# A Mamba-2 layer with a ternary MLP in fp32 on one core: G and B transposed made once per group instead of once per half step

## The chip, the cores and the metric

One core of one Trainium2 chip runs the whole program. The metric is the device time of one execution in microseconds (us), the median of several runs; less is better.

## The reference

```python
x = L0_attn_hidden_states                                   # (1, 1024, 512), fp32
x = x + layernorm(mamba(layernorm(x)))
x = x + layernorm(ffn(layernorm(x)))                        # int8-like gated MLP, 1376 wide

def mamba(h):          # H = 128 heads of P = 64, G = 8 groups of N = 128 states, chunks of 128 tokens
    proj = h @ in_proj_w.T                                  # gate | x, B, C | dt
    hBC = silu(causal_conv4(hBC) + conv_b)                  # x, B and C
    dt = softplus(dt + dt_bias);  A = -exp(A_log)
    # per chunk c and head h (B and C are those of the head's group):
    Gm[l, s] = sum_n C[l, n] * B[s, n]
    L[l, s]  = exp(cumsum(A dt)[l] - cumsum(A dt)[s])  for s <= l, else 0
    Y_diag   = (Gm * L) @ (x * dt)
    state'   = exp(A_last) * state + B.T @ (decay * x * dt)
    Y_off    = (C @ state) * exp(cumsum(A dt))
    y = Y_diag + Y_off + D * x
    y = rmsnorm(y) * norm_w * silu(gate)
    return y @ out_proj_w.T
```

Gm and B depend on the group and the chunk alone; 16 heads share them.

## The kernel before, in words

The program has a prelude, the main part (`mamba`) and the MLP (`ffn`). The main part goes over 8 groups. Group 0 and group 7 are written out; groups 1 to 6 are the body of a loop (`Fori` in `groups`), which every engine runs for itself. A group is worked on in two **half steps** (`half` 0 and 1; hs = 2g + half, so even half steps are the first halves) of 8 heads each, and a half step in 8 chunks of 128 tokens; n = 16g + 8 half + c counts chunks over the whole program, 128 in all. The order of the instructions is written out by hand for each engine, and semaphores tie them together.

What TensorE does in chunk n, in this order:
- in chunks 0, 1, 3, 4, 6 a **unit** (`unit`): 24 products of 512 columns for 128 channels of the next half step's x, or of the next group's B and C. An fp32 product by the weights is three products of rounded high and low parts (`product`)
- `yoff`, C times the state (in chunks without a unit ahead of the next step, otherwise behind the gate)
- `z_transpose`: four transposes of the gated output of chunk n−1 to `p_tr`; it waits for xtok(n), because both use that bank
- `gate`: 12 products to `p_gate`; it waits for the copy gb(n), since `p_gate` and `p_bg` share a PSUM bank
- B transposed times xdec to `p_state`
- the head products, 8 pairs of the matrix lm with xdt (semaphore `ydiag`); they wait for the multiply (`mmat`) and for xdt
- `to_tokens(n+1)`: four transposes of x for the next chunk to `p_tr` (`xtr`), then G (one product of bc by bc) and B transposed (one transpose) to `p_bg` (`bg`). All of it waits for `zl` and `gate_silu`
- `project_out(n−1)`: 12 products to `p_out`

bc holds B and C of the current group, the same for both half steps; the next group's land in bc_next and are copied by VectorE in the last chunk of a group.

The decay matrices: cumulative sums of A dt lie in DRAM. SyncE loads those of 8 heads, broadcast to 128 partitions, into abc[c % 2] (512 KB, `load_abc`). GpSimd masks them in place (`mask`, line 422, writes −1e30 above the diagonal), ScalarE takes their exp with a bias per partition into lm[c % 2] (`decays`, line 544, 8 instructions; semaphore `lmat`), and VectorE multiplies by G (line 882, `mmat`). `mask(n+1)` and `decays(n+1)` are issued in chunk n, the multiply at the start of chunk n+1. `load_abc` for chunk n+2 stands in chunk n of SyncE's list, and waits for `lmat` of chunk n, after which abc[c % 2] is free. SyncE's queue also carries the unit weights (`load_unit`, issued when GpSimd has split the one before, `unit_l`), tables (`load_tabs`, chunk 1), w_gate (chunk 1, waits for `out_l`) and w_out (chunk 6, waits for `gate_l`).

ScalarE copies the transposed tokens to xtok and G and B to gb (`tok_copies`, lines 549 and 551). GpSimd makes xdec, xdt and xskip from xtok (lines 472, 476, 482). VectorE adds the conv taps of the unit (line 699), multiplies silu into the gate (line 902, `gate_silu`), adds up y and multiplies it by the gate (line 718, `z`).

lm and gb take 8 KB and 1 KB per partition. In the prelude lm also holds soft, a_dt and acs_t for the softplus and the cumulative sums.

Of the kernel before, what the change touches and what calls it, by code (L numbers as in the profile page):

```python
# [34 lines left out]
CHUNK = 128  # L35
# [86 lines left out]
def mamba(nc, sem, sb, o):  # L122
# [17 lines left out]
    with inner:  # L140
        def t(name, shape, dt=F32):
            return sb(inner, name, shape, dt)
# [14 lines left out]
        lm = [t(f"lm{i}", [128, HH, CHUNK]) for i in range(2)]  # L157
        gb = t("gb", [128, 2, 128])
# [15 lines left out]
        soft, a_dt = lm[0][:, :, :], lm[1][:, :, :]  # L174
# [12 lines left out]
        acs_t = lm[1][:, :, :].rearrange("p h l -> p (h l)").rearrange("p (c h) -> p c h", c=NCH)  # L187
# [96 lines left out]
        def _(sp):  # L284
# [54 lines left out]
            def group(g, first, last):  # L339
                for half in range(2):  # L340
                    for c in range(NCH):
                        n = 16 * g + 8 * half + c
                        hs = 2 * g + half
                        more = not (last and half)
                        if last and half == 1 and c == 0:
                            sp.wait_ge(sem["xtr"], n)
                            sp.dma_start(x1, x.rearrange("(c p) d -> p c d", p=128)).then_inc(sem["fin_x"], 16)
                        if last and half == 1 and c in (0, 1):
                            sp.wait_ge(sem["unit_l"], LAST_UNIT + 1 + c)
                            load_unit(LAST_UNIT + 1 + c, FFN_TILE + c)  # L350
                        if c == 1 and more:
                            if not (first and half == 0):
                                sp.wait_ge(sem["y"], n - 1)
                            load_tabs(1 - half, hs + 1)
                            sp.wait_ge(sem["out_l"], XT * (hs + 1))
                            sp.dma_start(raw[:, 0:KT * HC], w_gate[hs + 1, :, :]).then_inc(sem["raw_in"], 16)
                        if c == 6 and more:
                            sp.wait_ge(sem["gate_l"], KT * (hs + 2))
                            sp.dma_start(raw[:, :], w_out[hs + 1, :, :]).then_inc(sem["raw_in"], 16)
                        if c < 6 or more:  # L360
                            sp.wait_ge(sem["lmat"], n + 1)
                            g2, h2 = norm_half(g, half + (c + 2) // NCH)
                            load_abc(c % 2, (c + 2) % NCH, (2 * g2 + h2) * HH)
                        s = split_in(c, half, last)
                        if s is not None and not (last and s == (0, XT - 1)):
                            gs, hf = norm_half(g, s[0])
                            sp.wait_ge(sem["unit_l"], unit_no(gs, hf, s[1]) + 1)
                            g2, h2 = norm_half(gs, hf + (s[1] + 1) // (XT + 1))
                            load_unit(unit_no(g2, h2, (s[1] + 1) % (XT + 1)), unit_tile(g2, h2, (s[1] + 1) % (XT + 1)))
            groups(sp, group)  # L370
# [141 lines left out]
        def _(act):  # L512
# [26 lines left out]
            def decays(n, c, half, g):  # L539
# [3 lines left out]
                for h in range(HH):  # L543
                    last = act.activation(lm[c % 2][:, h, :], abc[c % 2][:, h, :], ACT.Exp, bias=tabs[half][:, 0, c, h:h + 1])  # L544
                last.then_inc(sem["lmat"], 1)

            def tok_copies(n):
                act.wait_ge(sem["xtr"], n + 1)
                act.activation(xtok[:, :], p_tr, ACT.Copy).then_inc(sem["xtok"], 1)  # L549
                act.wait_ge(sem["bg"], n + 1)  # L550
                act.activation(gb[:, :, :].rearrange("p a n -> p (a n)"), p_bg, ACT.Copy).then_inc(sem["gb"], 1)  # L551
# [75 lines left out]
            tok_copies(0)  # L627
# [3 lines left out]
            def group(g, first, last):  # L631
                for half in range(2):
                    for c in range(NCH):
# [36 lines left out]
                        if c < NCH - 1 or more:  # L670
                            g2, h2 = norm_half(g, half + (c + 1) // NCH)
                            if not start:
                                act.wait_ge(sem["ydiag"], n)
# [6 lines left out]
                        if c < NCH - 1 or more:  # L680
                            act.wait_ge(sem["xskip"], n + 1)
                            act.wait_ge(sem["mmat"], n + 1)
                            tok_copies(n + 1)
# [11 lines left out]
        def _(dve):  # L695
# [177 lines left out]
            def group(g, first, last):  # L873
                for half in range(2):
                    for c in range(NCH):
# [5 lines left out]
                        dve.wait_ge(sem["gb"], n + 1)  # L881
                        dve.tensor_tensor(lm[c % 2][:, :, :], lm[c % 2][:, :, :],  # L882
                                          gb[:, 0, :].unsqueeze(1).to_broadcast([128, HH, CHUNK]), ALU.mult
# [9 lines left out]
                        if c == 7 and half == 1 and not last:  # L893
                            dve.wait_ge(sem["bg"], n + 1)
# [57 lines left out]
        def _(pe):  # L952
# [35 lines left out]
            def to_tokens(n, c, par, copies):  # L988
# [4 lines left out]
                if copies is not None:  # L993
                    pe.wait_ge(sem["bc_copied"], copies)
                pe.matmul(p_bg[:, 0:128], bc[:, 0, sl], bc[:, 1, sl], start=True, stop=True)
                pe.transpose(p_bg[:, 128:256], bc[:, 0, sl], ident[:, :]).then_inc(sem["bg"], 1)
# [50 lines left out]
            def group(g, first, last):  # L1047
                for half in range(2):
                    for c in range(NCH):
# [7 lines left out]
                        def gate():  # L1057
                            if c == 0:
                                pe.wait_ge(sem["gate_l"], KT * (hs + 1))
                            pe.wait_ge(sem["gb"], n + 1)  # L1060
# [23 lines left out]
                        if c < NCH - 1:  # L1084
# [4 lines left out]
                            pe.matmul(p_state, gb[:, 1, :], xdec[:, :], start=True, stop=True).then_inc(sem["states"], 1)  # L1089
# [4 lines left out]
                        for h in range(HH):  # L1094
                            hc = slice(h * HEAD_P, (h + 1) * HEAD_P)
                            mm = pe.matmul(p_ydiag[:, hc], lm[c % 2][:, h, :], xdt[:, hc], start=True, stop=True)  # L1096
                        mm.then_inc(sem["ydiag"], 1)
                        if c < NCH - 1 or more:
# [4 lines left out]
                            pe.wait_ge(sem["gate_silu"], n + 1)  # L1103
# [278 lines left out]
```

## Time and profile before

| | us |
|---|---|
| median of 3 runs | 2038.61 |
| lowest, highest | 2036.47, 2040.30 |
| span of the profiled execution, first to last instruction | 2034.5 |
| its own run time | not listed apart; the runs lie 2.0 to 5.8 above the span |
| TensorE busy | 1929.3 (95%) |
| VectorE, GpSimd, ScalarE busy | 1530.5, 1148.2, 1005.2 |
| DMA engines, mean | 21% of the time, 72 GB/s |

The profile is of one execution. Start times count from the span's start. A TensorE row's duration overlaps the next one's; what a row costs in a full stream is the distance between starts. Where an engine was idle before an instruction, the row has that time and what ended it in brackets. TensorE's clock has two levels, 2.4 and 1.2 GHz, and is given as a share of the upper one.

### The profile page before, as it was taken

Reading aid. Unit: us, or ns where it says so; the run is one execution under the profiler, and the core shown is the slowest. Engines: PE = TensorE matmul, PEld = TensorE weight load, DVE = VectorE, ACT = ScalarE, POOL = GpSimd, SP = SyncE. Lnnn points to the kernel's source line nnn. Section 1 sums busy time; section 2 is a strip of 40 time slices with the busy share of each in tenths; the row PEclk is TensorE's granted clock in tenths of the full one; section 3 lists DMA queues with packets and bytes.
Section 4 is the critical chain, followed back from the end, with each engine's and each line's share of the span. In section 5 each row is a group of like instructions: output and inputs, shape, how many; then the busy total and the mean of one; then the engine's idle time right before and its main releaser. Section 6 shows DMA issues by size and latency. Waiting matters only on the chain. (4 is left out here: it accounts for less than half of the span.)

```text
span 2034.5 us, 30312 instructions
## 1 busy us (share of the span) xinstructions
PE 1929.3 (95%) x9704; PEld 1562.3 (77%) x9704; DVE 1530.5 (75%) x1847; ACT 1005.2 (49%) x2280; POOL 1148.2 (56%) x851
## 2 busy tenths in 40 slices
PE   6499999999999999999999999999999999998996
PEld 5378888888788878888788878887888788776885
DVE  7877787777687767778677757777776877796777
ACT  5355555454455545555545545554555555532431
POOL 3475647566555665665555645566557475742433
PEclk9799999999999999999999999999999999988998
DMA  2321212122122221221222112222112122201211
GB/s 102 110 100 69 86 67 83 63 76 78 46 74 71 73 83 67 79 72 68 67 78 76 60 55 73 81 73 79 67 68 81 63 92 67 89 21 42 73 46 42
DMA packets 55536, 145.63 MB, mean 72 GB/s; under 512 B 11841, under 2 KB 17089, under 8 KB 51266
## 3 DMA queue, kind: packets, MB, share of 16 engines
q1 hardware_dynamic: 55362, 143.46, 20.7%
q8 instruction: 91, 1.49, 0.3%
q14 instruction: 83, 0.68, 0.1%
HBM read 138.19 MB, written 5.25 MB: 71 GB/s over the span
## 5 line engine op out<-in xcount | busy, mean ns | idle before, releaser
L699 DVE SCALAR_TENSOR_TENSOR xch<-psum,cw,xch 128x1023 f32<-128x1023 f32 x180 | 229.7, 1276 | 240.1 <-ACT xch L522 240.0
L544 ACT ACTIVATE lm<-abc,tabs 128x128 f32<-128x128 f32 x1024 | 312.8, 388 | 42.1 <-POOL abc L422 37.3
L958 PE MATMUL psum<-xt_h,unit_wh 128*128 128x512 f32 x656 | 264.3, 403 | 39.9 <-issue 24.2
L476 POOL TENSOR_TENSOR xdt<-xtok,tabs 128x512 f32<-128x512 f32 x128 | 207.9, 1624 | 166.6 <-ACT xtok L549 166.6
L1096 PEld LDWEIGHTS psum<-xdt,lm 128*128 128x128 f32 x2048 | 249.8, 193 | 63.4 <-issue 52.3
L472 POOL TENSOR_TENSOR xdec<-xtok,tabs 128x512 f32<-128x512 f32 x112 | 149.5, 1335 | 248.5 <-ACT xtok L549 234.7
L958 PE MATMUL psum<-xt_l,unit_wh 128*128 128x512 f32 x656 | 261.5, 399 | 0.0
L958 PE MATMUL psum<-xt_h,unit_wl 128*128 128x512 f32 x656 | 260.9, 398 | 0.0
L1096 PE MATMUL psum<-xdt,lm 128*128 128x64 f32 x2048 | 244.7, 273 | 6.5 <-DVE lm L882 6.5
L882 DVE TENSOR_TENSOR lm<-lm,gb 128x1024 f32<-128x1024 f32 x128 | 187.5, 1465 | 62.0 <-ACT gb L551 41.7
L958 PE MATMUL psum<-gate_wh,xt_h 128*128 128x512 f32 x512 | 212.6, 415 | 0.7 <-ACT gb L551 0.7
L958 PE MATMUL psum<-out_wh,zt_h 128*128 128x512 f32 x512 | 212.9, 416 | 0.0
L958 PE MATMUL psum<-gate_wl,xt_h 128*128 128x512 f32 x512 | 202.5, 395 | 0.0
L958 PE MATMUL psum<-out_wl,zt_h 128*128 128x512 f32 x512 | 202.2, 395 | 0.0
L958 PE MATMUL psum<-out_wh,zt_l 128*128 128x512 f32 x512 | 202.2, 395 | 0.0
L958 PE MATMUL psum<-gate_wh,xt_l 128*128 128x512 f32 x512 | 199.8, 390 | 0.0
L522 ACT ACTIVATE xch<-psum,cw 128x1024 f32<-128x1024 f32 x64 | 77.2, 1207 | 246.5 <-PE psum L958 246.4
L382 POOL TENSOR_TENSOR out_wl<-raw,out_wh 128x512 fp32r<-128x512 f32 x64 | 95.9, 1528 | 170.5 <-ACT out_wh L537 170.5
L958 PEld LDWEIGHTS psum<-xt_h,unit_wh 128*128 128x128 f32 x656 | 127.2, 194 | 70.1 <-issue 39.1
L665 ACT ACTIVATE zg<-psum 128x512 f32<-128x512 f32 x128 | 76.4, 597 | 207.4 <-PE psum L958 207.4
L482 POOL TENSOR_TENSOR xskip<-xtok,dskip 128x512 f32<-128x512 f32 x128 | 175.6, 1372 | 0.0
L382 POOL TENSOR_TENSOR gate_wl<-raw,gate_wh 128x512 fp32r<-128x512 f32 x64 | 97.9, 1531 | 117.6 <-ACT gate_wh L532 117.6
(172 smaller groups left out, 4288.1 us busy)
## 6 DMA issues: line engine op xcount, KB each, us to landing
abc<-acs_scratch SPq DMA_DIRECT2D x128, 512.0 KB, 3.8
unit_raw<-w_unit SPq DMA_DIRECT2D x79, 256.0 KB, 2.6
raw<-w_out SPq DMA_DIRECT2D x16, 1026.0 KB, 5.0
raw<-w_gate SPq DMA_DIRECT2D x16, 1024.0 KB, 4.8
f_raw<-w_unit SPq DMA_DIRECT2D x20, 256.0 KB, 2.6
down_raw<-w_down SPq DMA_DIRECT2D x11, 256.0 KB, 2.8
acc<-x SPq DMA_DIRECT2D x2, 1024.0 KB, 6.5
tables_scratch<-xch SPq DMA_DIRECT2D x1, 2048.0 KB, 7.6
```

The source lines that it names most:

```text
L382: pool.tensor_tensor(dst, src, high.bitcast(F32), ALU.subtract).then_inc(sem[done], 1)
L472: pool.tensor_tensor(heads(xdec[:, :]), heads(xtok[:, :]), per_head(tb[:, 2, c, :]), ALU.mult).then_inc(sem["xdec"], 1)
L476: pool.tensor_tensor(heads(xdt[:, :]), heads(xtok[:, :]), per_head(tb[:, 3, c, :]), ALU.mult).then_inc(sem["xdt"], 1)
L482: pool.tensor_tensor(heads(xskip[:, :]), heads(xtok[:, :]), per_head(dskip[half][:, :]), ALU.mult).then_inc(sem["xskip"], 1)
L522: act.activation(dst, prod, ACT.Identity, bias=w[:, 4:5], scale=w[:, 3:4]).then_inc(sem[done], 1)
L544: last = act.activation(lm[c % 2][:, h, :], abc[c % 2][:, h, :], ACT.Exp, bias=tabs[half][:, 0, c, h:h + 1])
L665: act.activation(zg[:, :], p_gate, ACT.Tanh, scale=0.5).then_inc(sem["gate_tanh"], 1)
L699: dve.scalar_tensor_tensor(dst[:, j:TOK], prod[:, 0:TOK - j], w[:, 3 - j:4 - j], dst[:, j:TOK], ALU.mult, ALU.add).then_inc(sem["tap"], 1)
L882: dve.tensor_tensor(lm[c % 2][:, :, :], lm[c % 2][:, :, :], gb[:, 0, :].unsqueeze(1).to_broadcast([128, HH, CHUNK]), ALU.mult).then_inc(se ...
L958: mm = pe.matmul(dst, a, b, start=(i == 0), stop=(i == n - 1))
L1096: mm = pe.matmul(p_ydiag[:, hc], lm[c % 2][:, h, :], xdt[:, hc], start=True, stop=True)
```

## The change

G and B transposed of a chunk are made in the first half step of a group only and kept in gb, which now has a place for each of the 8 chunks. The multiply and the state product of both half steps read them there. lm goes: the decays are taken in place in abc, the multiply is in place there too, and the head products read abc. So abc[c % 2] is free only after the head products, and `load_abc` waits for `ydiag` instead of `lmat`; on SyncE it moves behind `load_unit`. ScalarE's wait for `ydiag` ahead of the decays goes. On TensorE the wait for `gate_silu` moves from the token transposes to the product behind them (first half steps), and to `gate` of the next chunk (second half steps). The softplus data of the prelude use the halves of gb.

```diff
-        lm = [t(f"lm{i}", [128, HH, CHUNK]) for i in range(2)]
-        gb = t("gb", [128, 2, 128])
+        gb = t("gb", [128, NCH, 2, 128])
...
-        soft, a_dt = lm[0][:, :, :], lm[1][:, :, :]
+        gb_halves = gb[:, :, :, :].rearrange("p (i c) a n -> p i (c a) n", i=2)
+        soft, a_dt = gb_halves[:, 0, :, :], gb_halves[:, 1, :, :]
...
# SyncE, group
-                        if c < 6 or more:
-                            sp.wait_ge(sem["lmat"], n + 1)
-                            g2, h2 = norm_half(g, half + (c + 2) // NCH)
-                            load_abc(c % 2, (c + 2) % NCH, (2 * g2 + h2) * HH)
                         s = split_in(c, half, last)
                         if s is not None and not (last and s == (0, XT - 1)):
...
+                        if c < 6 or more:
+                            sp.wait_ge(sem["ydiag"], n + 1)
+                            g2, h2 = norm_half(g, half + (c + 2) // NCH)
+                            load_abc(c % 2, (c + 2) % NCH, (2 * g2 + h2) * HH)
# ScalarE
-                    last = act.activation(lm[c % 2][:, h, :], abc[c % 2][:, h, :], ACT.Exp, bias=tabs[half][:, 0, c, h:h + 1])
+                    last = act.activation(abc[c % 2][:, h, :], abc[c % 2][:, h, :], ACT.Exp, bias=tabs[half][:, 0, c, h:h + 1])
...
-                act.wait_ge(sem["bg"], n + 1)
-                act.activation(gb[:, :, :].rearrange("p a n -> p (a n)"), p_bg, ACT.Copy).then_inc(sem["gb"], 1)
+                if half == 0:
+                    act.wait_ge(sem["bg"], NCH * g + c + 1)
+                    act.activation(gb[:, c, :, :].rearrange("p a n -> p (a n)"), p_bg, ACT.Copy).then_inc(sem["gb"], 1)
...
-                            if not start:
-                                act.wait_ge(sem["ydiag"], n)
# VectorE
-                        dve.wait_ge(sem["gb"], n + 1)
-                        dve.tensor_tensor(lm[c % 2][:, :, :], lm[c % 2][:, :, :],
-                                          gb[:, 0, :].unsqueeze(1).to_broadcast([128, HH, CHUNK]), ALU.mult
+                        if half == 0:
+                            dve.wait_ge(sem["gb"], NCH * g + c + 1)
+                        dve.tensor_tensor(abc[c % 2][:, :, :], abc[c % 2][:, :, :],
+                                          gb[:, c, 0, :].unsqueeze(1).to_broadcast([128, HH, CHUNK]), ALU.mult
...
-                            dve.wait_ge(sem["bg"], n + 1)
# TensorE, to_tokens
-                if copies is not None:
-                    pe.wait_ge(sem["bc_copied"], copies)
-                pe.matmul(p_bg[:, 0:128], bc[:, 0, sl], bc[:, 1, sl], start=True, stop=True)
-                pe.transpose(p_bg[:, 128:256], bc[:, 0, sl], ident[:, :]).then_inc(sem["bg"], 1)
+                if par == 0:
+                    if copies is not None:
+                        pe.wait_ge(sem["bc_copied"], copies)
+                    if not (isinstance(n, int) and n == 0):
+                        pe.wait_ge(sem["gate_silu"], n)
+                    pe.matmul(p_bg[:, 0:128], bc[:, 0, sl], bc[:, 1, sl], start=True, stop=True)
+                    pe.transpose(p_bg[:, 128:256], bc[:, 0, sl], ident[:, :]).then_inc(sem["bg"], 1)
# TensorE, gate
-                            pe.wait_ge(sem["gb"], n + 1)
+                            if half == 0:
+                                pe.wait_ge(sem["gb"], NCH * g + c + 1)
+                            else:
+                                pe.wait_ge(sem["gate_silu"], n)
...
-                            pe.matmul(p_state, gb[:, 1, :], xdec[:, :], start=True, stop=True).then_inc(sem["states"], 1)
+                            pe.matmul(p_state, gb[:, c, 1, :], xdec[:, :], start=True, stop=True).then_inc(sem["states"], 1)
...
-                                mm = pe.matmul(p_ydiag[:, hc], lm[c % 2][:, h, :], xdt[:, hc], start=True, stop=True)
+                                mm = pe.matmul(p_ydiag[:, hc], abc[c % 2][:, h, :], xdt[:, hc], start=True, stop=True)
...
-                            pe.wait_ge(sem["gate_silu"], n + 1)
```

How the order of instructions moves, at two places. The first is TensorE at the end of half step 0, where the tokens of chunk 0 of half step 1 are transposed (names in front of `<-` are written, behind it read; in brackets the semaphores waited for). Before:

```order
L1096 MATMUL psum<-xdt,lm 128x64 [waits y,xdt,mmat]
L1096 MATMUL psum<-xdt,lm 128x64 x7
L991 MATMUL psum<-ident,xch 128x128 [waits gate_silu,zl,unit_done]
L991 MATMUL psum<-ident,xch 128x128 x3
L995 MATMUL psum<-bc 128x128
L996 MATMUL psum<-ident,bc 128x128
L958 MATMUL psum<-out_wh,zt_h 128x512 [waits zl,acc]
```

and in the changed kernel:

```order
L1101 MATMUL psum<-xdt,abc 128x64 [waits y,xdt,mmat]
L1101 MATMUL psum<-xdt,abc 128x64 x7
L990 MATMUL psum<-ident,xch 128x128 [waits zl,unit_done]
L990 MATMUL psum<-ident,xch 128x128 x3
L957 MATMUL psum<-out_wh,zt_h 128x512 [waits zl,acc]
```

The product of bc by bc (one row here, two on the engine) and the transpose of bc are gone, and the token transposes no longer wait for gate_silu.

The second is SyncE at the start of the loop's body, chunks 0 to 2 of a first half step (L287 is a unit's weights, L291 abc, L294 to L298 tables, L356 w_gate). Before:

```order
L287 ISA [waits unit_l]
L287 DMA unit_raw<-w_unit 128x512
L294 ISA [waits y]
L294 DMA tabs<-tables_scratch 128x256
L296 ISA
L296 DMA tabs<-chunk_decay_scratch 128x64
L298 ISA
L298 DMA dskip<-d_skip 128x8
L356 ISA [waits out_l]
L356 DMA raw<-w_gate 128x2048
L361 REGISTER_ALU
L291 ISA [waits lmat]
```

and in the changed kernel:

```order
L287 ISA [waits unit_l]
L287 DMA unit_raw<-w_unit 128x512
L367 ISA
L291 ISA [waits ydiag]
L291 DMA abc<-acs_scratch 128x1024
L294 ISA [waits y]
L294 DMA tabs<-tables_scratch 128x256
L296 ISA
L296 DMA tabs<-chunk_decay_scratch 128x64
L298 ISA
L298 DMA dskip<-d_skip 128x8
L356 ISA [waits out_l]
```

The load of abc in chunk 0 stood ahead of the unit's and now stands behind it, and it waits for the head products instead of the decays.

## Rows read from the trace of the kernel before

**Rows 1.** The page's busy times: engine, busy us, share of the span, instructions.
```profile
PE 1929.3 (95%) x9704; PEld 1562.3 (77%) x9704; DVE 1530.5 (75%) x1847; ACT 1005.2 (49%) x2280; POOL 1148.2 (56%) x851
```

**Rows 2.** Busy times by stretch: half steps 1 and 2, jump, last half step.
```profile
core 0: us, PE busy (x) PEld busy (x) DVE busy (x) ACT busy (x) POOL busy (x), PEclk, DMA share, GB/s
214.86:322.11 107.25, 107.25 (x557) 87.17 (x556) 83.46 (x97) 57.52 (x135) 65.57 (x48) 1.00 0.21 71
322.11:429.33 107.22, 107.22 (x557) 87.15 (x556) 81.12 (x96) 57.09 (x135) 64.62 (x48) 1.00 0.23 76
...
521.78:543.70 21.92, 16.89 (x79) 13.46 (x77) 9.84 (x11) 7.33 (x17) 13.26 (x12) 0.92 0.21 60
...
1742.24:1830.06 87.82, 80.05 (x396) 63.34 (x395) 75.35 (x129) 39.29 (x106) 50.64 (x43) 0.92 0.10 34
```

**Rows 3.** TensorE's timeline, half step 9, chunks 1 to 3: start, us, row.
```profile
1111.92 0.61 PE L991 MATMUL psum<-ident,xch 128*128 128x128 f32 x4
1112.37 0.39 PE L995 MATMUL psum<-bc 128*128 128x128 f32 x2
...
1112.93 0.39 PE L958 MATMUL psum<-out_wh,zt_l 128*128 128x512 f32 x1
...
1116.34 0.60 PE L1001 MATMUL psum<-ident,zg 128*128 128x128 f32 x4
...
1117.01 0.39 PE L958 MATMUL psum<-gate_wh,xt_l 128*128 128x512 f32 x1
...
1120.41 1.89 PE L1096 MATMUL psum<-xdt,lm 128*128 128x64 f32 x16
1122.14 0.61 PE L991 MATMUL psum<-ident,xch 128*128 128x128 f32 x4
...
1131.18 0.60 PE L1001 MATMUL psum<-ident,zg 128*128 128x128 f32 x4
```

**Rows 4.** The same stretch on ScalarE, VectorE and GpSimd, chunk 2.
```profile
1115.28 0.58 ACT L549 ACTIVATE xtok<-psum 128x512 f32<-128x512 f32 x1
...
1114.96 0.69 DVE L718 TENSOR_TENSOR zg<-y,zg 128x512 f32<-128x512 f32 x1
...
1117.66 2.03 POOL L476 TENSOR_TENSOR xdt<-xtok,tabs 128x512 f32<-128x512 f32 x1
```

**Rows 5.** Timeline at the first jump back of the loop, VectorE and TensorE.
```profile
522.93 0.67 DVE L902 SCALAR_TENSOR_TENSOR zg<-zg,psum 128x512 f32<-128x512 f32 x1
...
521.78 1.90 PE L1096 MATMUL psum<-xdt,lm 128*128 128x64 f32 x16
523.75 0.63 PE L991 MATMUL psum<-ident,xch 128*128 128x128 f32 x4
524.21 0.39 PE L995 MATMUL psum<-bc 128*128 128x128 f32 x2
...
532.46 0.53 PE L958 MATMUL psum<-xt_h,unit_wh 128*128 128x512 f32 x1 [4.97 <-issue]
```

**Rows 6.** TensorE's timeline in the first chunk of all.
```profile
109.59 1.12 PE L991 MATMUL psum<-ident,xch 128*128 128x128 f32 x4 [1.13 <-DVE zg L902]
110.50 0.64 PE L995 MATMUL psum<-bc 128*128 128x128 f32 x2
```

**Rows 7.** Timeline at the last half step's start, ScalarE and TensorE.
```profile
1749.83 0.57 ACT L549 ACTIVATE xtok<-psum 128x512 f32<-128x512 f32 x1
...
1750.46 0.66 PE L1001 MATMUL psum<-ident,zg 128*128 128x128 f32 x4 [1.90 <-ACT xtok L549]
```

**Rows 8.** Load of abc (the page's DMA issues), and its users in half step 9.
```profile
abc<-acs_scratch SPq DMA_DIRECT2D x128, 512.0 KB, 3.8
...
1120.64 1.09 POOL L422 TENSOR_SCALAR_AFFINE_SELECT abc<-abc 128x1024 f32<-128x1024 f32 x1
1121.70 1.71 POOL L382 TENSOR_TENSOR unit_wl<-unit_raw,unit_wh 128x512 fp32r<-128x512 f32 x1
...
1129.51 1.09 POOL L422 TENSOR_SCALAR_AFFINE_SELECT abc<-abc 128x1024 f32<-128x1024 f32 x1
...
1124.12 0.57 ACT L549 ACTIVATE xtok<-psum 128x512 f32<-128x512 f32 x1
```

More of the change, by code:

```diff
@@ L186, in mamba @@
         dts = bc_next[:, 1, :].rearrange("p (c h) -> p c h", c=NCH)
-        acs_t = lm[1][:, :, :].rearrange("p h l -> p (h l)").rearrange("p (c h) -> p c h", c=NCH)
+        acs_t = gb_halves[:, 1, :, :]
         p_dt = psum[:, 2:4, :].rearrange("p b n -> p (b n)").rearrange("p (c h) -> p c h", c=NCH)
@@ L543, in decays, with tok_copies @@
                 for h in range(HH):
-                    last = act.activation(lm[c % 2][:, h, :], abc[c % 2][:, h, :], ACT.Exp, bias=tabs[half][:, 0, c, h:h + 1])
+                    last = act.activation(abc[c % 2][:, h, :], abc[c % 2][:, h, :], ACT.Exp, bias=tabs[half][:, 0, c, h:h + 1])
                 last.then_inc(sem["lmat"], 1)
-            def tok_copies(n):
+            def tok_copies(n, g, half, c):
                 act.wait_ge(sem["xtr"], n + 1)
                 act.activation(xtok[:, :], p_tr, ACT.Copy).then_inc(sem["xtok"], 1)
-                act.wait_ge(sem["bg"], n + 1)
-                act.activation(gb[:, :, :].rearrange("p a n -> p (a n)"), p_bg, ACT.Copy).then_inc(sem["gb"], 1)
+                if half == 0:
+                    act.wait_ge(sem["bg"], NCH * g + c + 1)
+                    act.activation(gb[:, c, :, :].rearrange("p a n -> p (a n)"), p_bg, ACT.Copy).then_inc(sem["gb"], 1)
             def z_high(m):
@@ L626, in _ @@
             tanh_unit(conv_no(6), PRE_DST[6])
-            tok_copies(0)
+            tok_copies(0, 0, 0, 0)
             act.wait_ge(sem["dtacs_t"], 2)
@@ L682, in group @@
                             act.wait_ge(sem["mmat"], n + 1)
-                            tok_copies(n + 1)
+                            tok_copies(n + 1, g2, h2 % 2, (c + 1) % NCH)
                         if start:
```

## The prediction

> **What bounds the kernel now.** I read the page's busy times first, then the busy times by stretch, then the timeline of one stretch on TensorE, and last those of the engines that feed it. TensorE is busy 95% of the span, the next engine, VectorE, 75% [rows 1]. A share alone says little, so I looked at single half steps (a group's heads are worked on in two of them, eight chunks each). In half steps 1 and 2 TensorE is busy for 107.25 of 107.25 us and for 107.22 of 107.22 us, at a granted clock of 1.00, its upper level of 2.4 GHz [rows 2]. From the end of the first chunk of the program to the last half step it never waits for more than some 0.2 us, apart from the jump back of the group loop; what it issues there is the time. So one row less on TensorE is worth its spacing, and work taken from ScalarE is worth nothing by itself.
>
> There are three exceptions. At each jump back of the loop TensorE sits idle for 4.97 us and then runs at the lower clock for a while [rows 5]: the chunk takes 21.92 us at a mean clock of 0.92 [rows 2]. In the first chunk it waits 1.13 us for VectorE before the transposes [rows 6]. And the last half step takes 87.82 us with TensorE busy for 80.05 and VectorE for 75.35 [rows 2]: no conv units are left there, the closing norms lie on VectorE, and from its third chunk on TensorE waits for VectorE.
>
> **The change, part by part.**
>
> *The product and the transpose left out.* `to_tokens` issues four transposes, then (two rows for the fp32 product, one for the transpose) G and B transposed. From the first of its transposes to the second product row of `project_out` it takes 1112.93 − 1111.92 = 1.01 us; the same distance behind `z_transpose`, which is four transposes and a product without G and B, is 1117.01 − 1116.34 = 0.67 us [rows 3]. So the part costs 0.34 us, measured as spacing. Durations would give more (0.39 us for the product's two rows alone) because rows overlap. It goes in the 64 chunks of the odd half steps. In 58 of them TensorE is the bound: 8 in each of groups 0 to 6, and in group 7 the one for chunk 0 (issued in the half step before) and the one for chunk 1, which stands ahead of the project_out that releases `out_high`, the chunk-1 copy and so the 1.90 us wait at 1750.46 [rows 7]: that whole chain moves ahead. 58 × 0.34 = **19.7 us**. The other 6 I count as nothing, their cover being VectorE's work; if it did not cover them they would give 2.0 us more, the upper end.
>
> Is the gain kept? The tight place is a chunk without a unit that follows one with a unit (chunks 2, 5 and 7). There `z_transpose` needs the copy xtok on ScalarE. ScalarE's and VectorE's chain to it hangs on the end of the unit, one chunk earlier, and does not move. The copy ends at 1115.28 + 0.58 = 1115.86 [rows 4], the transposes start at 1116.34 [rows 3]: 0.48 us of room. They can start about 0.15 us after their input (1115.86 + 0.15 = 1116.01), and will want to at 1116.00. So the 0.34 us just fit. The VectorE product z ends at 1115.65, 0.69 us ahead, and xdt on GpSimd at 1119.69 against 1120.41, 0.72 us ahead [rows 3, 4]: both fit. If the copy's 0.48 us were already all needed, the 3 chunks in 8 would lose their gain; that end is a rival below.
>
> Beside this row stands a rule of the Trainium skill, TensorE: Matmul & The Clock Gate, section on the back-to-back issue gap: in a stream of weight loads and matmuls with 128 columns each matmul takes about 81 ns. By that figure, as an estimate, three rows would cost 0.24 us and the 58 chunks 14.1 us instead of 19.7. The rows show 0.11 us for each transpose of `to_tokens` (1112.37 − 1111.92 = 0.45 us for four) [rows 3], so the measurement is taken.
>
> *Waits moved on TensorE.* Before, the token transposes waited for gate_silu, because G and B overwrite the gate's bank. Now only the product waits for it, and in odd half steps nothing in `to_tokens` does; the gate product waits for gate_silu of the chunk before instead, which was done a `project_out` earlier, so that wait is free, and so is the wait for the copy gb that it replaces. Two places gain. In the last chunk of each group the copy of bc puts gate_silu late: it ends at 523.60, and the transposes start at 523.75, which is 1.97 us after the head products; elsewhere it is 1122.14 − 1120.41 = 1.73 us [rows 3, 5]. Afterwards the transposes run in that time and the product follows silu by 0.15 us, at 523.75 instead of 524.21: 0.46 us, of which 0.34 is already counted. 7 × 0.12 = **0.8 us**. In the first chunk the four transposes (110.50 − 109.59 = 0.91 us at the lower clock) move into the wait for silu [rows 6]: **0.9 us**.
>
> *Copies to gb.* 64 copies leave ScalarE, which is busy 49% [rows 1] and for whose copy of gb TensorE waits nowhere but once behind the first chunk: 0. The multiply on VectorE now waits for gb only in even half steps; it has the same size, 0. Decays in place write abc instead of lm: same ScalarE instructions, 0. Their wait for ydiag goes; it never ended last in the full half steps, 0. The softplus start uses the room of gb instead of lm: same instructions, 0.
>
> *The reload of abc, on SyncE's queue.* It waited for lmat (decays read) and now waits for ydiag (head products read), and stands behind the load of the unit instead of ahead. Its queue holds nothing else that is due then: the unit load no longer has it in front; tabs are for the next half step, w_gate waits for out_l, which comes after ydiag of chunk 0, and w_out follows one 512 KB transfer later. The first user is the mask on GpSimd. For chunk 3 ydiag of chunk 1 ends at about 1112.1, where the token transposes follow [rows 3], and the mask comes at 1120.64 [rows 8]: 8.5 us for a transfer of 3.8. The tightest is chunk 4: its load waits behind the unit load, which waits for the split at 1121.70 + 1.71 = 1123.4, and the mask is at 1129.51 [rows 8]: 6.1 us for 3.8 and the unit's 256 KB in front. Even a late one is covered there, since the decays of chunk 4 come behind the gate product of chunk 3, which starts only after 1131.18 [rows 3]. Cost 0; bounds below.
>
> *Sum.* 19.7 + 0.8 + 0.9 = 21.4 us. The profiled execution's span is 2034.5 us; its own run time is not listed apart, and the runs shown lie 2.0 to 5.8 us above that span. The span should become 2013.1 us; the median 2038.61 − 21.4 = **2017.2 us**, 1.05% less. About 0.2%, 4 us, is what a measurement of this kernel can tell from no change.
>
> **Rivals.**
>
> 1. *The xtok copy takes the gain in chunks 2, 5, 7.* For it: 0.48 us of room against 0.34 plus the start of a weight load. Against: the place where a late copy did hold the transposes, 1750.40 to 1750.46 [rows 7], shows a start within 0.06 to 0.15 us. It would take 3 × 7 × 0.34 = 7.1 us back: 2024.3 us.
> 2. *The jump back gets dearer.* TensorE's loop body gets shorter, but the pause waits for nothing that the profile shows, and what runs behind it at the lower clock costs another (1 − 0.92) × 21.92 = 1.75 us [rows 2]. If as much again came at each of the five jumps, 5 × 1.7 = 8.5 us: 2025.7 us. It may as well go the other way, 2009.
> 3. *The reload comes too late (slower).* Place: the mask of chunk 3 and of chunk 6, which ScalarE's decays follow at once, in front of the xtok copy that ends at 1124.69, 6.49 us ahead of `z_transpose` at 1131.18 [rows 3, 8]. It decides once a load takes longer than 8.5 + 6.5 = 15.0 us from ydiag; each us beyond costs two chunks in each of 15 half steps, 30 us. At 16 us the time is 2017.2 + 30 = 2047 us, slower by 0.4%. For it: every load now starts later, by the time from decays to head products. Against: 3.8 us is the median of 128 loads [rows 8], a quarter of what it takes, with the DMA engines at 20 to 23% [rows 2]. The Trainium skill, DMA: Bandwidth & Descriptors, section on issuing engines not being separate queues, says that transfers share the same 16 engines and interleave; so the unit load just ahead can stretch it, but 256 KB more cannot make 15 us of it.
>
> **How the numbers follow.** Forecast 0.74; rival 1 0.09; rival 2 0.09, about half each way; rival 3 0.03; the six chunks of the last half step giving too, 2015.2, 0.05. The low end takes in those 2.0 us and 2.1 us of the spread of the runs shown: 2013. The high end reaches to rival 1, 2024.5; it leaves out rivals 2 and 3. Faster by over 0.2% are the forecast, rivals 1 and 2 and the last case, 0.97, less 0.03 for rivals 1 and 2 together (2032.8) with one more small loss, which would end within 0.2%: faster 0.94, same 0.03, slower 0.03.
>
> **What would show it.** Half steps 1, 3, 5 should go from 107.25 to about 104.9 us (7 × 0.34 inside, the eighth in the half step before), even ones from 107.22 to 106.9; 192 fewer rows of matmul on TensorE; about 1.0 us between token transposes and the second row of `project_out` in even half steps, 0.67 in odd ones. The jump chunk from 21.92 to some 21.5. `z_transpose` in chunks 2, 5, 7 of odd half steps starting 0.1 to 0.2 us after the xtok copy without growing idle time. The mask on GpSimd not waiting for a DMA by more than some tenths. Wrong would be: idle time on TensorE before `z_transpose` or before the head products, masks that start with a DMA as their releaser and ScalarE's decays behind them, or a pause at the jump longer than 5 us.

## The result and the profile after

| | before | after |
|---|---|---|
| median of 4 runs each, same chip, us | 2037.54 | 1988.58 |
| lowest, highest | 2036.03, 2040.30 | 1987.59, 1989.99 |
| ratio, 95% interval | | 0.976, 0.9747 to 0.9773 |
| span of the profiled execution | 2034.5 | 1987.3 |

The change makes the kernel 49.0 us faster, not the 21.4 us that was forecast; the time lies 24.4 us below the low end of the range. One run of all that follow, one of the four of experiment 1 (2183.3 us at a mean granted clock of 0.84, where all others have 0.97 to 0.99), was slow: it counts in the median of those four, 2007.39 us, and in no ratio. The page of the changed kernel, its busy times first:

```profile
PE 1897.3 (95%) x9512; PEld 1531.8 (77%) x9512; DVE 1531.7 (77%) x1847; ACT 988.6 (50%) x2216; POOL 1147.8 (58%) x851
```

192 rows of matmul fewer on TensorE and 64 copies fewer on ScalarE, as the change says [rows 1]. The busy times by stretch (half steps 0, 1 and 2, the first jump back of the loop, the last half step; each from one start of the head products to another, as in [rows 2]):

```profile
core 0: us, PE busy (x) PEld busy (x) DVE busy (x) ACT busy (x) POOL busy (x), PEclk, DMA share, GB/s
106.83:214.87 108.04, 105.10 (x542) 84.52 (x543) 84.62 (x96) 57.57 (x135) 69.47 (x54) 1.00 0.22 75
214.87:319.75 104.88, 104.88 (x537) 84.80 (x536) 81.51 (x97) 55.55 (x128) 65.69 (x48) 1.00 0.22 73
319.75:426.62 106.87, 106.87 (x554) 86.80 (x553) 80.56 (x96) 56.79 (x134) 64.67 (x48) 1.00 0.23 75
516.70:532.55 15.85, 15.28 (x78) 12.25 (x77) 10.42 (x12) 7.34 (x17) 13.62 (x12) 1.00 0.23 70
1693.34:1781.67 88.33, 75.29 (x376) 58.92 (x374) 77.90 (x129) 38.02 (x100) 50.58 (x43) 0.94 0.13 47
```

Read beside [rows 2]: half step 1 is 2.37 us shorter (7 × 0.34), half step 2 is 0.35 us shorter. Both are what was forecast, to a hundredth. But the jump takes 15.85 us where it took 21.92, at a clock of 1.00 instead of 0.92. The five jumps took 21.92, 21.93, 22.33, 22.12 and 22.32 us before, 110.6 in sum, and take 15.86, 16.03, 16.34, 16.17 and 16.08 now, 80.5 in sum: **30.1 us**, for which the prediction had 5 × 0.46 us at most. The timeline of TensorE there, for which [rows 5] has the rows of before:

```profile
516.70 1.90 PE L1101 MATMUL psum<-xdt,abc 128*128 128x64 f32 x16
518.43 0.61 PE L990 MATMUL psum<-ident,xch 128*128 128x128 f32 x4
518.97 0.46 PE L997 MATMUL psum<-bc 128*128 128x128 f32 x2
...
521.94 0.39 PE L957 MATMUL psum<-out_wl,zt_h 128*128 128x512 f32 x1
522.90 0.49 PE L957 MATMUL psum<-xt_h,unit_wh 128*128 128x512 f32 x1 [0.57 <-issue]
523.23 0.39 PE L957 MATMUL psum<-xt_h,unit_wl 128*128 128x512 f32 x1
```

The rows from 516.70 to 521.94 are the last of the loop's body, the row at 522.90 is its first. TensorE stood idle for 4.97 us between them before and does for 0.57 us now. "issue" says that no semaphore and no transfer of data held it. Of the 6 us of a jump 4.4 are the idle time, and most of the rest is the half clock (1.2 GHz) behind it, which no longer comes: rows of 512 columns stand 0.23 us apart at once.

**Adding up.** The head products of the last chunk start 48.4 us earlier (1830.06 to 1781.67). The jumps give 30.1 of it and the steady rows 19.1; the prelude takes 0.4 back (first head products at 106.83 instead of 106.46) and the last half step 0.5. What follows the last chunk takes 1.2 us more, so 47.2 us of span are left. So a part of the program that the diff does not touch gave three fifths of the gain. That is the question of the experiments.

### The profile page after: what moved, and what is told of

It reads as the page before. It is cut to its first block and busy times, and to the rows that moved or that the text cites. A ratio compares the mean times of both kernels' runs of the same rounds, so it can differ in the third digit from the quotient of the medians.

```text
span 1987.3 us, 29759 instructions
## 1 busy us (share of the span) xinstructions
PE 1897.3 (95%) x9512; PEld 1531.8 (77%) x9512; DVE 1531.7 (77%) x1847; ACT 988.6 (50%) x2216; POOL 1147.8 (58%) x851
## 3 DMA queue, kind: packets, MB, share of 16 engines
q8 instruction: 86, 1.41, 0.3%
## 5 line engine op out<-in xcount | busy, mean ns | idle before, releaser
L544 ACT ACTIVATE abc<-abc,tabs 128x128 f32<-128x128 f32 x1024 | 312.8, 388 | 53.3 <-POOL abc L422 52.3
L1101 PEld LDWEIGHTS psum<-xdt,abc 128*128 128x128 f32 x2048 | 250.7, 193 | 67.9 <-issue 51.4
L476 POOL TENSOR_TENSOR xdt<-xtok,tabs 128x512 f32<-128x512 f32 x128 | 202.8, 1584 | 159.1 <-ACT xtok L549 159.1
L957 PE MATMUL psum<-xt_h,unit_wh 128*128 128x512 f32 x656 | 259.1, 395 | 20.4 <-DVE bc L698 12.4
L957 PE MATMUL psum<-xt_l,unit_wh 128*128 128x512 f32 x656 | 257.1, 392 | 0.0
L957 PE MATMUL psum<-xt_h,unit_wl 128*128 128x512 f32 x656 | 256.8, 391 | 0.0
L1101 PE MATMUL psum<-xdt,abc 128*128 128x64 f32 x2048 | 245.8, 274 | 10.6 <-DVE abc L882 10.6
L882 DVE TENSOR_TENSOR abc<-abc,gb 128x1024 f32<-128x1024 f32 x128 | 183.7, 1435 | 41.6 <-ACT gb L552 20.1
```

The costliest lines, as they stand in the source:

```text
L476: pool.tensor_tensor(heads(xdt[:, :]), heads(xtok[:, :]), per_head(tb[:, 3, c, :]), ALU.mult).then_inc(sem["xdt"], 1)
L544: last = act.activation(abc[c % 2][:, h, :], abc[c % 2][:, h, :], ACT.Exp, bias=tabs[half][:, 0, c, h:h + 1])
L882: dve.tensor_tensor(abc[c % 2][:, :, :], abc[c % 2][:, :, :], gb[:, c, 0, :].unsqueeze(1).to_broadcast([128, HH, CHUNK]), ALU.mult).then_i ...
L957: mm = pe.matmul(dst, a, b, start=(i == 0), stop=(i == n - 1))
L1101: mm = pe.matmul(p_ydiag[:, hc], abc[c % 2][:, h, :], xdt[:, hc], start=True, stop=True)
```

## The experiments

The theory after the result (called P below): the price of the jump back hangs on where the loop's first instruction stands in TensorE's stream of instructions. The page's row of the queue that carries TensorE's instructions, of the changed kernel:

```profile
q8 instruction: 86, 1.41, 0.3%
```

86 packets for 1.41 MB are 16 KB each; there were 91 before. Instructions are thus brought in blocks. That these are TensorE's blocks I take from the count: the trace of the kernel before has 20,575 instructions of TensorE, 80 blocks of 256 (the jumps ask for some twice), and the other engines' some 9,700 fit the second such queue, q14, with its packets of 8 KB. In the built programs (two instructions for a row of the rounded or transposed kind, four for an fp32 product) TensorE's loop starts at number 2753 before and at 2693 after. I call the remainder by 256 its **place**: 193 before, 133 after; experiment 9 bears out that 256 is the period. The Trainium skill, Runtime: NRT & Kernel Launch, section Instruction fetch mechanics, states that instructions are refilled in blocks of 16 KB, 256 of them, one after the other, and that a taken branch to a block that isn't there has to fetch it before going on. Nothing in the change aims at this: it takes 60 instructions from TensorE's list ahead of the loop, most of them the three rows less in each of eight chunks of the written-out group 0.

Rivals: a wait or transfer that the change moved away from the jump (W), or the place of the body's end (E). To shift a loop I put in waits for `ident_ready`, which has long been reached; two such lines are one instruction, so P lines at each of two spots are P instructions:

```diff
             pe.wait_ge(sem["ident_ready"], 1)
+            for _ in range(P):
+                pe.wait_ge(sem["ident_ready"], 1)
...
             unit(4, 0, 4)
+            for _ in range(P):
+                pe.wait_ge(sem["ident_ready"], 1)
             pe.wait_ge(sem["scan"], NCH)
```

**1. The kernel before, 32 instructions more** (P = 32, place 225).

> The kernel before, with 32 instructions more on TensorE ahead of the group loop (64 waits that are already met, two to an instruction), nothing else. By the built program the loop's first instruction is number 2753 of TensorE's stream before (193 in units of 256 instructions, which is what one 16 KB packet of the page's instruction queue holds), 2693 after the change (133), 2785 here (225). Theory P (place of the loop's start in those units): the pause of 4.97 us at each of the five jumps goes, the jump chunk falls from about 22.1 to about 16.3 us, the time from 2037.5 to about 2008 us. Rival W (the pause shrank because of the waits, rows and loads that the change moved around the jump): nothing changes, 2037 us, jump chunk 22 us. Rival E (place of the loop's last instruction, 7 before, 149 after, 39 here) expects the same as P here.

Measured: 2007.39 us against 2039.07 for the kernel before on the same chip, ratio 0.9843 (0.9822 to 0.9864). The jump chunks take 15.90, 15.55, 15.68, 15.91 and 15.62 us, the half steps stay at 107.25 and 107.22. TensorE's first row behind the first jump:

```profile
527.03 0.50 PE L958 MATMUL psum<-xt_h,unit_wh 128*128 128x512 f32 x1 [0.56 <-issue]
```

Half step 1 and that jump, by stretch:

```profile
213.83:321.08 107.25, 107.25 (x558) 87.12 (x556) 83.45 (x97) 57.52 (x135) 65.59 (x48) 1.00 0.20 71
520.75:536.65 15.90, 15.27 (x78) 12.30 (x77) 9.75 (x11) 7.34 (x17) 13.28 (x12) 1.00 0.25 79
```

Nothing of the change is in this kernel, and the pause is gone: W falls.

**2. The kernel before, 196 more** (P = 196, place 133, that of the changed kernel).

> The kernel before with 196 instructions more on TensorE ahead of the loop, so that the loop starts at 133 of 256, as in the changed kernel. P: jump chunk near the changed kernel's 16.1 us plus 0.1 for the wait that the change took out there, time about 2008 us (the instructions themselves stand in waits of the prelude; up to 3 us if they don't fit). W: 2037 us. If the pause depended on the prelude's length in another way, this and the run with 32 would differ.

Measured: 2010.18 us, ratio 0.9868 (0.9849 to 0.9888). Three jump chunks take 15.6 to 15.7 us, two take 19.20 and 18.74. The first of the dear ones:

```profile
528.56 0.49 PE L958 MATMUL psum<-xt_h,unit_wh 128*128 128x512 f32 x1 [2.23 <-issue]
```

So this place is a cheap one too, with something beside it that comes and goes; see the last section.

**3. The changed kernel, 60 more** (P = 60, place 193, that of the kernel before).

> The changed kernel with 60 instructions more on TensorE ahead of the loop, which puts the loop's start back at 193 of 256, where it was before. P: the pause of 5 us and the lower clock behind it come back at all five jumps, jump chunk about 21.8 us, time 1988.6 + 30 = 2018 us, which is what the prediction had. W: no pause, 1989 us. E (loop end at 209): no pause, 1989 us.

Measured: 2018.0 us, ratio to before 0.9905 (0.9885 to 0.9925). Jump chunks 22.76, 22.29, 22.28, 21.56 and 23.74 us. By stretch, half step 1 and the first jump:

```profile
213.92:318.80 104.88, 104.88 (x537) 84.80 (x536) 81.49 (x97) 55.62 (x128) 65.66 (x48) 1.00 0.21 73
515.75:538.51 22.76, 18.18 (x78) 14.34 (x77) 10.69 (x12) 7.33 (x17) 13.54 (x12) 0.85 0.16 50
```

The first row behind that jump:

```profile
525.96 0.79 PE L957 MATMUL psum<-xt_h,unit_wh 128*128 128x512 f32 x1 [4.58 <-issue]
```

The pause and the lower clock are back in the changed kernel, and with them its time is the one that was forecast (2017.2). P holds both ways.

**4. The kernel before, 32 more at the end of the loop's body** (place of the start 193 as before, of the end 39 instead of 7).

```diff
                             project_out(n - 1)
+                if not first:
+                    for _ in range(64):
+                        pe.wait_ge(sem["ident_ready"], 1)
             groups(pe, group)
```

> The kernel before with 32 instructions more at the end of the loop's body (and of the last group), so that the loop's start stays at 193 and its end moves from 7 to 39 of 256. P: the pause stays, jump chunk 22 us or some tenths more, time 2037 to 2040 us. E: the pause goes, about 2008 us. W: the pause stays.

Measured: 2055.86 us, ratio 1.008 (1.0064 to 1.0097). The jump chunks take 25.45 to 25.85 us, 3.5 us more than before; TensorE's first row behind the first of them:

```profile
538.58 0.80 PE L958 MATMUL psum<-xt_h,unit_wh 128*128 128x512 f32 x1 [8.23 <-POOL unit_wl L382]
```

E falls as an explanation of the gain, since moving the end took nothing away. But the pause got 3.3 us longer. That much the added waits take: they run one after the other, some 0.1 us apart, while TensorE works off the rows issued before them, and the jump stands behind them:

```profile
L1116 PEldq EVENT_SEMAPHORE  x32: 51/51/51, 526.9 to 530.3; - x32
L268 PEldq COMPARE_BRANCH  x1: 5027/5027/5027, 530.5 to 530.5; - x1
```

The jump instruction starts 5.9 us behind the head products, 2.4 us in the kernel before. It also holds for 5.03 us instead of 3.34, while the second block then comes sooner; why stays open. The releaser named is no cause: GpSimd had this unit's unit_wl at 528.06, and the one that ends at 537.88 is for a later unit; in the kernel before the same instruction of GpSimd starts only at 533.76, behind the row at 532.46 [rows 5].

**5. The changed kernel, 92 more** (P = 92, place 225), and **6. the changed kernel itself again**, on one chip.

> The changed kernel with 92 more instructions on TensorE ahead of the loop (waits that are already met): its loop starts at place 225 of 256, the place that gave jump chunks of 15.5 to 15.9 us in the kernel before with 32 more, instead of 133. Theory P (the price of the jump back hangs on the place of the loop's first instruction in the blocks of 256): still short jumps, 15.5 to 16.1 us a jump chunk, half steps 104.9 and 106.9, time 1986 to 1990 us, so the same as the changed kernel within 0.2%. Theory R (133 is itself a lucky place, and any other is dearer; or the length of the body matters as well as its start): jump chunks of 18 to 23 us, time 2000 to 2025 us.

> The changed kernel itself, beside the others on this chip. Theory P: 1988.6 within 0.2%, jump chunks 15.8 to 16.4 us. It is here for the comparison with the one that has 92 instructions more: a difference of over 0.2% between the two would say that place 133 and place 225 are not worth the same.

Measured: 1988.95 us, ratio 0.9755 (0.9739 to 0.9771), and 1988.66 us, ratio 0.9751 (0.9735 to 0.9767). Jump chunks 15.98 to 16.45 us and 15.99 to 16.26 us. Places 133 and 225 are worth the same; of the places tried none is better than the one that the change happens to have.

**7. The changed kernel with G and B made in both half steps again** (P = 44, place 225).

```diff
-                if half == 0:
-                    act.wait_ge(sem["bg"], NCH * g + c + 1)
+                act.wait_ge(sem["bg"], n + 1)
...
-                if par == 0:
-                    if copies is not None:
...
+                if copies is not None:
...
+                if not (isinstance(n, int) and n == 0):
+                    pe.wait_ge(sem["gate_silu"], n)
+                pe.matmul(p_bg[:, 0:128], bc[:, 0, sl], bc[:, 1, sl], start=True, stop=True)
+                pe.transpose(p_bg[:, 128:256], bc[:, 0, sl], ident[:, :]).then_inc(sem["bg"], 1)
```

> The changed kernel in everything (decays in place, G and B transposed in a slot per chunk, reload of abc behind the diagonal products, order of SyncE) but that G and B transposed are made and copied in both half steps, with TensorE's wait for the gate's silu kept behind the diagonal products; 44 instructions ahead of the loop put its start at 225, as in the changed kernel with 92 more beside it. Theory of the prediction (TensorE's rows for G and B are 0.34 us in each chunk on the path, nothing else of the steady state counts): odd half steps at 107.25 again, even ones at 107.2, jump chunks 15.5 to 16.1, time longer than that kernel's by 58 x 0.34 = 19.7 us, between 2004 and 2009 us. Rival (part of the steady gain comes from VectorE's or ScalarE's shorter waits, from ScalarE's eviction of G and B gone, or from the later reload): odd half steps between 105 and 107, time 1990 to 2003 us.

Measured: 2006.86 us, ratio 0.9848 (0.9828 to 0.9868), 17.9 us above experiment 5 on the same chip. Its half steps are those of the kernel before:

```profile
213.50:320.75 107.25, 107.25 (x557) 87.13 (x556) 83.52 (x97) 57.53 (x135) 65.40 (x48) 1.00 0.22 72
320.75:427.97 107.22, 107.22 (x557) 87.12 (x556) 81.26 (x96) 57.07 (x135) 64.80 (x48) 1.00 0.22 75
```

What this kernel keeps of the change gives none of the steady gain: the in-place decays, the place per chunk in gb and the later reload. The three rows went back together with the copies to gb and with the waits for them; that it is the rows which count is read from TensorE, which is busy for 107.25 of 107.25 us there, so that it waits for no copy.

**8. The kernel before with SyncE's part alone** (P = 32, place 225): `load_abc` stands behind `load_unit` and waits for `ydiag` instead of `lmat`.

> The kernel before with its loop started at 225 (32 more instructions on TensorE, as in the first experiment: 2007.4 us), and of the change only SyncE's part: abc's next tile is asked for behind the next unit's load and waits for the diagonal products instead of the decays. Theory of the prediction (the reload has some 50 us of room, so its later start costs nothing): 2007.4 within 0.2%, half steps 107.25 and 107.22. Rival (the later loads collide with others on the queue, or they free queues at the jump and this gave part of the short jump): 2003 or less, or 2012 or more, with a wait of GpSimd's masks for the load in the profile.

Measured: 2006.89 us, ratio 0.9842 (0.9825 to 0.9858); experiment 1 had 0.9843. Half steps 107.25 and 107.22. The reload costs nothing, as forecast.

**9 to 12. Other places, the changed kernel** (one run each; 2035.92 us for the kernel before on that chip).

> The changed kernel with 316 more met waits on TensorE ahead of the loop: its loop starts at place 193 of 256 again, one whole block of 256 instructions behind the start of the kernel with 60 more. Theory P with a period of 256: jump chunks of 21.5 to 24 us as there, half steps 104.9 and 106.9, time 2016 to 2021 us. Rival (what counts is the loop's place in the whole stream, or how much stands ahead of it, not its place in a block): jump chunks of 15.8 to 16.4, time 1987 to 1992 us.

> The changed kernel with 52 more: the loop starts at place 185, 8 instructions ahead of the dear place. It is to find how wide the dear stretch is. Narrow (the pause comes where a block's edge falls inside the first few instructions behind the jump): jump chunks of 15.8 to 16.4, some 1989 us. Wide (any start in the last part of a block but its very end): 21 to 24, some 2016 us. No sum says which; I hold wide for somewhat likelier.

> The changed kernel with 76 more: the loop starts at place 209, 16 behind the dear place 193 and 16 ahead of the cheap place 225. If the dear stretch is narrow around 193: jump chunks of 15.8 to 16.4, some 1989 us; if it reaches on to 209: 21 to 24, some 2016 us. No sum says which; even.

> The changed kernel with 124 more: the loop starts at place 1, the first instructions of a block as counted in the program built. If the counted edges are those that count, the whole block stands ready with the first fetch: jump chunks of 15.5 to 16.4, some 1989 us. If the edges lie elsewhere (the count has an offset), a start at 1 is a place like 133: 15.8 to 16.4 too. A dear jump here, 18 us or more, would say that the dear stretch is far wider than 193 to 209 or that there is more than one.

All places of the changed kernel together (for 52, 76, 124 and 316 more the time is that of a single run):

| more | start, place | the five jump chunks, us | sum | time, us |
|---|---|---|---|---|
| 0 | 2693, 133 | 15.86, 16.03, 16.34, 16.17, 16.08 | 80.5 | 1988.58 |
| 52 | 2745, 185 | 22.12, 21.62, 21.51, 20.81, 21.51 | 107.6 | 2015.18 |
| 60 | 2753, 193 | 22.76, 22.29, 22.28, 21.56, 23.74 | 112.6 | 2018.0 |
| 76 | 2769, 209 | 16.38, 18.99, 17.55, 19.09, 15.96 | 88.0 | 1995.22 |
| 92 | 2785, 225 | 16.32, 16.08, 16.44, 16.45, 15.98 | 81.3 | 1988.95 |
| 124 | 2817, 1 | 15.91, 15.79, 16.34, 16.14, 15.86 | 80.0 | 1990.54 |
| 316 | 3009, 193 | 22.46, 24.76, 22.00, 24.23, 22.34 | 115.8 | 2027.54 |

The last row has the same place as 60 more, one block on, and the same pause: the period of 256 holds. Its time is 2027.54, over the expected 2016 to 2021: 316 waits make the first head products start at 112.70 instead of 106.87, and two jumps took over 24 us. The rows at place 185 say the most:

```profile
523.23 0.49 PE L957 MATMUL psum<-xt_h,unit_wh 128*128 128x512 f32 x1 [1.15 <-issue]
523.56 0.40 PE L957 MATMUL psum<-xt_h,unit_wl 128*128 128x512 f32 x1
523.80 0.40 PE L957 MATMUL psum<-xt_l,unit_wh 128*128 128x512 f32 x1
524.03 0.39 PE L957 MATMUL psum<-xt_h,unit_wh 128*128 128x512 f32 x1
528.21 0.71 PE L957 MATMUL psum<-xt_h,unit_wl 128*128 128x512 f32 x1 [3.79 <-issue]
528.71 0.63 PE L957 MATMUL psum<-xt_l,unit_wh 128*128 128x512 f32 x1
```

Four rows run, and then TensorE stands for 3.79 us with no one to wait for. The loop's body begins with two instructions that leave no row, and each row here is two (weights, matmul): 185 + 2 + 4 × 2 = 195. With the start at 193 the pause stands ahead of the first row, at 193 + 2 = 195. Eight instructions earlier in the stream, the pause comes four rows later in the program: it stays at one place of the stream. So a block's edge lies at 195 as I count (from the built program's first instruction, with what the chip has ahead of that not in it).

The traces also have TensorE's jump instruction and the loop's first instruction behind it. Of the kernel before, then of the changed one:

```profile
L268 PEldq COMPARE_BRANCH  x1: 3342/3342/3342, 524.2 to 524.2; - x1
L268 PEldq FUSED_REGOPS  x1: 55/55/55, 527.6 to 527.6; - x1
...
L268 PEldq COMPARE_BRANCH  x1: 3352/3352/3352, 519.3 to 519.3; - x1
L268 PEldq FUSED_REGOPS  x1: 55/55/55, 522.7 to 522.7; - x1
```

The jump holds TensorE's instructions for 3.34 us in the one and 3.35 us in the other, and most of that is hidden under rows issued before. The two instructions without a row follow at once in both. Then the changed kernel's first row starts at 522.90, while that of the kernel before, the third instruction, comes at 532.46, 4.8 us behind the second. The gain at the jump starts there. And the packets of q8 fit: in the kernel before two come behind the jump, from 525.17 to 526.10 and from 530.10 to 531.17; the first two instructions follow the end of the one by 1.5 us, the first row follows the end of the other by 1.3 us. In the changed kernel the first row follows the first packet (to 521.37) by 1.5 us. At place 185 the first row comes 1.6 us behind the end of the first packet (521.64), the fifth 1.3 us behind that of the second (526.89). Over all fourteen traces, experiment 4 included, the first row starts 1.3 to 1.8 us behind the end of a packet in 67 of 70 jumps; the other three (2.2 to 3.0 us) are among the eight of the last section.

So the pause is the time until the next block is there. It shows when little work is left in the block jumped to: none at 193, four rows at 185. At 133, 62 instructions are left, at 225 or 1 most of a block, and no row behind the first waits. The Trainium skill's sentence on the block that has to be fetched fits the hold at the jump instruction and the short pause that it leaves (0.56 to 1.15 us at the first jump, but for place 193 and experiment 2); the long one is the block behind it.

## Why the prediction was wrong

**The step that failed** is the jump, counted as unchanged. The prediction read [rows 5] as it should: 4.97 us of idle time, "the pause waits for nothing that the profile shows", and held that the jump chunk would go "from 21.92 to some 21.5". A wait for which the profile has no releaser is not a constant of the chip. It had a cause that the diff moves: 60 instructions fewer ahead of the loop shift its start from place 193 to 133. Experiments 1 and 3 turn it off in the kernel before and on in the changed one; with the place as before, the changed kernel takes 2018.0 us, inside the range of 2013 to 2024.5. What the pause waits for is the block of instructions behind the one jumped to. Rival 2 named the jump and that "it may as well go the other way", but sized it by the lower clock alone, 1.7 us a jump, where it was 6.0, and gave it some 4 or 5 in 100.

**The steady rows, 19.7 us:** right in size and place, 19.1 us between the traces. 56 of the 58 chunks gave their 0.34 us; the two of group 7 gave none (half step 14 takes 96.44 us in both). In the odd half steps it is each chunk, 15.67 to 15.33, 10.22 to 9.88, 9.36 to 9.02 in half step 9. Experiments 5 and 7 put the rows back alone and get 17.9 us between the medians of runs that lie up to 7 us apart. By the 81 ns a matmul that the prediction set beside it from the Trainium skill (TensorE: Matmul & The Clock Gate, section on the back-to-back issue gap), the same rows would, as an estimate, have been worth 14.1 us; the measured spacing, 0.11 us for a transpose and 0.34 us for the three rows, was the one to take.

**Waits moved, 0.8 us:** hardly there. The last chunk of group 0 takes 14.80 us in both kernels, that of group 6, with no jump back behind it, 14.97 us instead of 15.05. At the cheap places the jump chunk did not get shorter at all: 15.55 to 15.91 us in the kernel before (experiment 1), 15.46 to 16.10 with the rows back (experiment 7), 15.98 to 16.45 without them (experiment 5). The work ahead of the jump ends earlier, and the idle time behind it grows by as much: the first row there follows the packet that brings its block, as the traces above show, and not TensorE's work. The jump instruction itself comes no earlier, 2.56 us behind the head products in experiment 5 against 2.36 to 2.45 us in experiment 1.

**The first chunk, 0.9 us:** not there. The transposes do start earlier, ahead of the wait for silu:

```profile
108.67 0.61 PE L990 MATMUL psum<-ident,xch 128*128 128x128 f32 x4
...
109.96 0.49 PE L997 MATMUL psum<-bc 128*128 128x128 f32 x2 [0.69 <-DVE zg L901]
...
122.54 1.13 PE L1094 MATMUL psum<-xdec,gb 128*128 128x512 f32 x2 [1.56 <-POOL xdec L472]
```

but from these head products to the next it is 16.76 us, as before: the state product of chunk 1 now waits 1.56 us for xdec from GpSimd, where it waited 0.48. The term left out what was late next.

**Counted at nothing, rightly:** the decays in place (experiment 7) and the reload (experiment 8; in the changed kernel the load takes 3.7 us from issue to landing, and masks wait 0.5 us for it in all), and by all that the steady rows show ScalarE's copies too. **Rival 1:** the xtok copy just fits, as worked out. In the changed kernel it ends at 1086.66 in chunk 2 of half step 9, and `z_transpose` follows 0.18 us later with no idle time:

```profile
1086.09 0.57 ACT L549 ACTIVATE xtok<-psum 128x512 f32<-128x512 f32 x1
1086.84 0.60 PE L1003 MATMUL psum<-ident,zg 128*128 128x128 f32 x4
```

**Rival 3** did not come either. **The last half step** gave nothing (87.82 to 88.33 us); in the other kernels it took 87.3 to 92.1 us with no order in it.

## What to carry to other kernels

Where a loop's jump shows idle time "<-issue", an edit ahead of the loop can switch it on or off, as it did here: put its whole price in the range (here 6 us a jump, 30 us in all, more than the edit itself). Judge a change to a looped program at equal places, by padding both kernels with a few met waits: this one is worth 2007 against 1989 us, 0.9%, and the other 1.5% was to be had for 32 instructions that do nothing. And work saved ahead of a pause is no gain where the pause's end doesn't hang on it.

## What the runs showed of the hardware

- A jump back holds TensorE's instructions for 3.3 to 4.0 us in 57 of 70 jumps, wherever the loop starts (0.08 us where the jump isn't taken); the other 13 are experiment 4 and the eight below, 4.5 to 5.2 us. Rows issued before hide it but for 0.2 to 1.2 us where the block jumped to holds enough work (62 instructions did). Where it ends within ten instructions, the jump chunk takes 4.6 to 8.7 us more (experiment 4 aside), a part of it for the half clock behind the pause.
- Eight of the jumps measured took 1 to 3.5 us more than the others of their kernel: two in experiment 2 (19.20, 18.74 us), three at place 209, three at place 193 (23.74, 24.76, 24.23 us). In all eight two packets of q8 started 0.3 to 0.5 us apart, in no other jump did they. By the count both are TensorE's own blocks; what asked for the second one stays open.
- Two executions of the same kernel can differ by 3 us in the first half step: 108.04 us at a clock of 1.00 in the first profile of the changed kernel, 111.23 us in the second:

```profile
107.64:218.87 111.23, 108.30 (x542) 87.29 (x542) 83.66 (x96) 57.30 (x135) 68.67 (x54) 0.97 0.22 73
```
